# The second spectral layer with rounded operands, and the two real frequency columns merged, in an eight-core Fourier-mixing kernel

## The chip, the cores and the metric

The kernel runs on all 8 cores of one Trainium2 chip. Every core runs the same program on its own data, and no core waits for another. The time is that of the slowest core in device microseconds (us). PE is TensorE, DVE is VectorE, ACT is ScalarE, POOL is GpSimd and SP is SyncE, whose queue issues all DMAs here.

## The reference

```
x: 16 images of 32x32 pixels, 384 channels, float32
v = groupnorm(x)                                   # 32 groups
h = star_scale * relu(v @ w_pw1)**2 + star_bias    # 768 channels
f = rfft2(h)                 # 32 rows x 17 columns of complex numbers
f = f.reshape(8 blocks of 96 channels)
o1 = relu(complex(f @ w1) + b1)                    # layer 1
o2 = softshrink(complex(o1 @ w2) + b2, 0.01)       # layer 2
y = irfft2(o2) + h
x = x + y @ w_pw2
x = x + mixture_of_4_stencil_experts(groupnorm(x)) # gates from pooled means
```

Of the inverse transform `irfft2` only the real part of columns 0 and 16 enters the result; the other 15 columns enter with both parts.

## The kernel before

Each core works through six images in turn (b = 0 to 5): four whose pooled means the gates need, then two of its own, for which it also runs the expert part. One image is a chain of stages on PE, and PE is in order, so each stage starts where the one ahead ends.

- **pw1** (L551 to L553): 16 tiles of 384 columns, each of 9 matmuls. Operands are split into a rounded upper part and a lower part (`xn_hi`, `xn_lo`, `w_pw1_hi`, `w_pw1_lo`, type fp32r), and three products stand for one float32 product. Between them lie the inverse transform of the image before and the first half of the forward transform (L562).
- **layer stage**: the units u = 0 to 8. A unit is two of the eight channel blocks (`PAIRS`) for one half of the frequency columns (`SPLIT`: half 0 is 256 wide, half 1 is 288). In step u, PE runs layer 1 of unit u (L584 for channels 0 to 127 of each block, L594 for the rest, in pairs of 64 output columns), then layer 2 of unit v = u - 1 (L610 over 128 rows, L620 over the remaining two times 64 rows, in pairs). Both use plain float32 operands. Up to u = 4, one or two groups of the forward transform lie in each step.
- ACT takes layer 1 out of PSUM with relu into `mid` (L895). DVE takes layer 2 out with two instructions of softshrink for each of the four results of a unit (L1049, L1053; `shrunk`), in order n = 0 to 31 (n = 4v to 4v + 3), into `mix_soft` or `last_soft`. The next layer 2 waits for the banks that these free.
- The results of blocks 3 and 7 come out on the wrong partitions. SP moves them with three DMAs for each half of the columns and each half m of the channels (`move_last`, L498, "pieces"), once `shrunk` has made them.
- **pw2** (L639 to L641): nine groups of 128 rows (two frequency columns, real and imaginary, 32 rows each; the ninth has one column and 64 rows), each of three products over 6 channel tiles. A group is worked in two parts, m = 0 and m = 1, of nine matmuls. Seven groups go through m = 0 first. `mix_hi` comes from ACT (L902), `mix_lo` from POOL (L1441). DVE adds the bias (`pw2_out`, L1058).
- **inverse columns** (L686, L687, L690): the ninth group and the first share one place, by two narrow matmuls.

DVE and PE meet once more in the stage: the statistics of the image before (`within`, L1094 to L1100) must be through DVE before PE can pass the `group_mean` at L537 in step u = 5, which stands ahead of the L620 part of unit 4. Before the next image's data `xin` is free, SP loads it (1.5 MB in three DMAs, L483) between steps 3 and 5.

Of the kernel before, what the change touches and what calls it, by code (L numbers as in the profile page):

```python
# [28 lines left out]
SPLIT = ((0, H * (WF // 2)), (H * (WF // 2), NF))  # L29
HALF = SPLIT[1][1] - SPLIT[1][0]  # L30
# [9 lines left out]
NP2 = (WF + 1) // 2  # L40
# [22 lines left out]
INV = [(0, 0), (W // 2, 0), (W // 2 - 1, 0), (W // 2 - 1, 1)] + [(f, p) for f in range(1, W // 2 - 1) for p in (0, 1)]  # L63
# [15 lines left out]
def dft_constants(core):  # L79
# [5 lines left out]
    for n, (f, p) in enumerate(INV):  # L85
        a = two_pi * w * f / W
        row_inv[n] = norm * (1 if f in (0, W // 2) else 2) * (np.cos(a) if p == 0 else -np.sin(a))
# [12 lines left out]
    last = np.zeros((P, 2 * H))  # L100
    last[:2 * H] = col_inv(FREQ[-1:], INV[2:4])

# [5 lines left out]
    for e in range(E):  # L108
# [7 lines left out]
        "col_inv0": col_inv(FREQ[:2], INV[:2]),  # L116
        "col_inv": col_inv(FREQ[2:4], INV[4:8]),
        "col_inv_last": last,
# [55 lines left out]
def build(nc, x, w_pw1, star, mlp1_in, mlp2_in, w_pw2, c1w, c1b, clw, clb, c2, gate_w, gate_b, tables, stencils, out, at):  # L174
    with ExitStack() as ctx:
# [9 lines left out]
        pw2_bank = bank[6:8] + bank[0:4] + bank[5:8]  # L185
# [63 lines left out]
        clw_sb = sb("clw_sb", [KK * R, KK, R])  # L249
        pool_in = sb("pool_in", [P, KC, NGATE])  # L250

        def table(name, rows_=P):
# [6 lines left out]
            spec_flat[:, i * C:(i + 1) * C] for i in range(NP2, NP2 + NT)]  # L259
# [10 lines left out]
        taps_out = mix_flat[0:SK, 512:512 + E * NV * KK * R].rearrange("p (e v d o) -> p e v d o", e=E, v=NV, d=KK)  # L270
        xn_place = nc.alloc_sbuf_tensor_at("xn_place", [P, KC, TOK], F32, offset=xn_hi_at)
# [3 lines left out]
        expert_all = nc.alloc_sbuf_tensor_at("expert_all", [SK, OWN * TOK], F32R, offset=spec_at + (NP2 + NT) * C * 4)  # L275
# [6 lines left out]
        bias_rows = nc.alloc_sbuf_tensor_at("bias_rows", [P, 2 * HT, 2, 2, H], F32, offset=hid1_at)  # L282
# [19 lines left out]
        chain1, var1, rstd1, xn_ready = sem("chain1"), sem("var1"), sem("rstd1"), sem("xn_ready")  # L302
        bias2_step, twice_ps = sem("bias2_step"), sem("twice_ps")
# [7 lines left out]
        l1_ps, mid_sb = sem("l1_ps"), sem("mid_sb")  # L311
# [136 lines left out]
        def _(sp):  # L448
# [8 lines left out]
            sp.dma_start(w1[:, :, 0, :], mlp1_in[0:BS].rearrange("p k a o -> p k (a o)")).then_inc(const_in, 16)  # L457
# [74 lines left out]
        def _(pe):  # L532
# [1007 lines left out]
```

## Time and profile before

| | us |
|---|---|
| median of 3 runs | 882.04 (881.96 to 884.28) |
| profiled execution | 885.4 |
| its span on the slowest core (6) | 883.6 |
| spans of the 8 cores | 874.3 to 883.6 |

The profiled execution is one execution of the program. Busy times of matmuls overlap, since they are pipelined: the time that a run of matmuls costs is read from one start to the next. Images 1 to 4 repeat each other to 0.1 us: pw1 starts every 131.07 us. Image 2 stands for them below: its layer stage starts at 338.69 us and its pw2 at 395.51 us.

### The profile page before, as it was taken

Reading aid. Unit: us, or ns where it says so; the run is one execution under the profiler, and the core shown is the slowest. Engines: PE = TensorE matmul, PEld = TensorE weight load, DVE = VectorE, ACT = ScalarE, POOL = GpSimd, SP = SyncE. Lnnn points to the kernel's source line nnn. Section 1 sums busy time; section 2 is a strip of 40 time slices with the busy share of each in tenths; the row PEclk is TensorE's granted clock in tenths of the full one; section 3 lists DMA queues with packets and bytes.
Section 4 is the critical chain, followed back from the end, with each engine's and each line's share of the span. In section 5 each row is a group of like instructions: output and inputs, shape, how many; then the busy total and the mean of one; then the engine's idle time right before and its main releaser. Section 6 shows DMA issues by size and latency. Waiting matters only on the chain.

```text
span 883.6 us, 12839 instructions; the slowest of 8 cores (874.3 to 883.6 us)
## 1 busy us (share of the span) xinstructions
PE 834.2 (94%) x4862; PEld 676.9 (77%) x4862; DVE 537.8 (61%) x1300; ACT 257.5 (29%) x494; POOL 272.3 (31%) x407
## 2 busy tenths in 40 slices
PE   0969999999999999999999999999999999989986
PEld 0966659998659997669997669997669997648952
DVE  4472856366866267866277866277778177752464
ACT  2232332233232233232233232333322333222212
POOL 0351163143233144133243143243242243133000
PEclk9996999999999999999999999999999999999978
DMA  9420100200300200400200401100401100310003
GB/s 238 94 67 7 31 9 20 72 7 14 95 22 15 72 7 14 99 21 21 62 9 17 100 17 42 41 7 20 104 10 42 41 7 20 88 19 17 7 0 143
DMA packets 20001, 38.40 MB, mean 43 GB/s; under 512 B 8516, under 2 KB 9604, under 8 KB 19812
## 3 DMA queue, kind: packets, MB, share of 16 engines
q1 hardware_dynamic: 19940, 37.58, 16.6%
q8 instruction: 40, 0.66, 0.3%
q14 instruction: 21, 0.17, 0.1%
HBM read 24.39 MB, written 3.15 MB: 31 GB/s over the span
## 4 chain that ended last, share of the span: by engine, by line
PE 87%; DVE 7%; DMA 2%; issue 1%; ACT 1%; SPq 1%; POOL 0%; DVEq 0%; ACTq 0%; POOLq 0%
PE bank L584 10%; PE bank L610 9%; PE bank L562 8%; PE bank L639 6%; PE bank L640 6%; PE bank L641 6%; PE bank L551 6%; PE bank L594 6%; PE bank L553 6%; PE bank L552 6%; PE bank L620 5%; PE bank L690 4%; PE bank L713 3%; PE bank L700 2%; PE bank L747 1%; DMA tab<-in_tables 1%
## 5 line engine op out<-in xcount | busy, mean ns | idle before, releaser
L1427 POOL TENSOR_TENSOR hid<-hid 128x384 f32<-128x384 f32 x96 | 86.0, 896 | 223.2 <-ACT hid L869 223.2
L1441 POOL TENSOR_TENSOR mix_lo<-mix_soft,mix_hi 128x512 fp32r<-128x512 f32 (+1 forms) x72 | 95.2, 1355 | 135.0 <-ACT mix_hi L902 135.0
L639 PE MATMUL bank<-w_pw_hi,mix_hi 128*128 128x384 f32 (+1 forms) x324 | 110.7, 342 | 1.0 <-ACT xn_place L923 0.7
L640 PE MATMUL bank<-w_pw_lo,mix_hi 128*128 128x384 f32 (+1 forms) x324 | 109.0, 336 | 0.0
L641 PE MATMUL bank<-w_pw_hi,mix_lo 128*128 128x384 f32 (+1 forms) x324 | 108.9, 336 | 0.0
L551 PE MATMUL bank<-w_pw_hi,xn_hi 128*128 128x384 f32 x288 | 101.9, 354 | 7.2 <-DVE xn_lo L1122 7.2
L610 PE MATMUL bank<-mid,w2x 128*96 128x256 f32 (+1 forms) x384 | 104.9, 407 | 3.9 <-DVE last_soft L1053 2.2
L584 PE MATMUL bank<-spec,w 96*128 96x256 f32 (+1 forms) x384 | 102.2, 411 | 3.4 <-ACT w2y L941 3.4
L553 PE MATMUL bank<-w_pw_hi,xn_lo 128*128 128x384 f32 x288 | 97.8, 340 | 0.0
L552 PE MATMUL bank<-w_pw_lo,xn_hi 128*128 128x384 f32 x288 | 97.7, 339 | 0.0
L584 PEld LDWEIGHTS bank<-spec,w 96*128 96x128 f32 x384 | 71.6, 195 | 25.7 <-issue 13.4
L610 PEld LDWEIGHTS bank<-mid,w2x 128*96 128x96 f32 x384 | 58.2, 165 | 42.7 <-issue 23.5
L1049 DVE SCALAR_TENSOR_TENSOR mix_soft<-bank,above_at,spec 96x256 f32<-96x256 f32 (+1 forms) x144 | 70.3, 488 | 33.5 <-PE bank L620 33.5
L562 PEld LDWEIGHTS bank<-tab,hid 128*128 128x128 f32 x576 | 73.8, 191 | 20.1 <-issue 17.6
L562 PE MATMUL bank<-tab,hid 128*128 128x136 f32 x576 | 83.2, 288 | 4.2 <-DVE mix L1026 4.2
L1014 DVE TENSOR_TENSOR hid<-hid 128x384 f32<-128x384 f32 x48 | 27.8, 580 | 96.2 <-POOL hid L1427 96.2
L869 ACT ACTIVATE hid<-bank 128x384 f32<-128x384 f32 x96 | 47.2, 492 | 134.2 <-PE bank L553 134.2
L441 POOL TENSOR_TENSOR spec<-mix 128x136 f32<-128x136 f32 x72 | 34.3, 497 | 140.5 <-DVE mix L1026 140.5
L1053 DVE SCALAR_TENSOR_TENSOR mix_soft<-bank,below_at,mix_soft 96x256 f32<-96x256 f32 (+1 forms) x144 | 71.6, 497 | 5.1
L895 ACT ACTIVATE mid<-bank,bias1x 128x256 f32<-128x256 f32 (+1 forms) x96 | 46.7, 487 | 87.6 <-PE bank L584 87.6
L1024 DVE TENSOR_TENSOR mix<-bank,mix 128x272 f32<-128x272 f32 x72 | 31.7, 440 | 63.7 <-ACT mix L882 62.5
L639 PEld LDWEIGHTS bank<-w_pw_hi,mix_hi 128*128 128x128 f32 (+1 forms) x324 | 59.0, 182 | 5.1 <-issue 2.5
(168 smaller groups left out, 1322.6 us busy)
## 6 DMA issues: line engine op xcount, KB each, us to landing
xin<-in_x SPq DMA_DIRECT2D x33, 512.0 KB, 6.4
spec<-spec SPq DMA_DIRECT2D x36, 136.0 KB, 2.3
mix_soft<-last_soft SPq DMA_DIRECT2D x36, 72.0 KB, 2.1
mix_soft<-last_soft SPq DMA_DIRECT2D x36, 64.0 KB, 2.7
x_last<-in_x SPq DMA_DIRECT2D x3, 512.0 KB, 6.9
out<-xin SPq DMA_DIRECT2D x6, 256.0 KB, 2.3
out<-x_last SPq DMA_DIRECT2D x6, 256.0 KB, 2.7
hid<-in_w_pw SPq DMA_DIRECT2D x3, 384.0 KB, 13.0
```

The source lines that it names most:

```text
L551: mm(o, hi, w_pw1_hi[:, k, cols], start=(k == 0), stop=False)
L552: mm(o, hi, w_pw1_lo[:, k, cols], start=False, stop=False)
L553: i = mm(o, xn_lo[:, k, t], w_pw1_hi[:, k, cols], start=False, stop=(k == KC - 1))
L562: i = mm(fold_banks(b, tile, parity)[t // 2][:, t % 2 * 2 * NFOLD:(t % 2 + 1) * 2 * NFOLD], hid_m[m][:, 2 * t + 1 - parity, j * P:(j + 1) ...
L584: t = mm(o, w1[:, kb, r, 0:P], spec[:, slot(kb), r, lo:hi], start=(r == 0), stop=(r == 1))
L610: mm(l2_bank[l2_at(n)][0:BS, 0:hi - lo], w2x[:, kb, part * BS:(part + 1) * BS], mid[:, v % 2, i % 2, 0:hi - lo], start=True, stop=False)
L639: mm(o, hi, w_pw2_hi[:, k, :], start=(k == 0), stop=False)
L640: mm(o, hi, w_pw2_lo[:, k, :], start=False, stop=False)
L641: t = mm(o, lo, w_pw2_hi[:, k, :], start=False, stop=(k == 2 * HT - 1))
L1053: v.scalar_tensor_tensor(into, z, below_at[:, kb, part:part + 1], into, ALU.min, ALU.add).then_inc(soft_sb, 1)
L1427: g.tensor_tensor(r, r, r, ALU.mult).then_inc(square_sb, 1)
L1441: g.tensor_tensor(half_of(mix_lo[tile], half), half_of(mix_soft[tile], half), half_of(mix_hi[:, tile], half), ALU.subtract).then_inc(mix_s ...
```

## The change

Layer 2 no longer multiplies float32 operands. ACT writes a rounded copy of each `mid` part (`mid_hi`, 24 more instructions for each image), POOL subtracts it from `mid` in place (`hidden_lo`, 24 more), and PE runs three fp32r products where it ran one float32 product. The weights are split once at the start. The rounded copies lie in the memory of `mix_hi`.

Of frequency columns 0 and 16 only what the inverse needs is kept: after the pieces have landed, DVE forms one complex column of them (`real_columns`, 12 instructions for each m), which takes the place of column 1. pw2 then has eight full groups, and the two narrow matmuls of the inverse become one full one. ACT and POOL start m = 0 one step later, and for m = 1 the upper columns go first. The halves change places: half 0 is 288 wide now, half 1 is 256. The constant bias is sent through w_pw2 twice, since the merged column has another one.

```
-SPLIT = ((0, H * (WF // 2)), (H * (WF // 2), NF))
+SPLIT = ((0, H * (WF // 2 + 1)), (H * (WF // 2 + 1), NF))
-NP2 = (WF + 1) // 2
+NP2 = WF // 2
+OUT_ORDER = tuple(range(NP2 // 2, NP2)) + tuple(range(NP2 // 2))
...
             def layer2_x(b, v, i):
-                mm(l2_bank[l2_at(n)][0:BS, 0:hi - lo], w2x[:, kb, part * BS:(part + 1) * BS], mid[:, v % 2, i % 2, 0:hi - lo],
-                   start=True, stop=False)
+                upper, lower = (a[:, v % 2, i % 2, 0:hi - lo] for a in (mid_hi[v // 4], mid_lo))
+                mm(o, w2x_hi[:, kb, cols], upper, start=True, stop=False)
+                mm(o, w2x_lo[:, kb, cols], upper, start=False, stop=False)
+                mm(o, w2x_hi[:, kb, cols], lower, start=False, stop=False)
...
-                    if not tail and u == 5:
-                        bias_through()
+                    if not tail and u in (5, 6):
+                        bias_through(u - 5)
...
 (ACT, hidden)
+                act.wait_ge(mid_sb, 3 * UNITS * b + c + 1)
+                fn(mid_hi[u // 4][:, u % 2, i, 0:hi - lo], mid[:, u % 2, i, 0:hi - lo], ACT.Copy).then_inc(mid_hi_sb, 1)
...
+            def real_columns(b, m):
+                dve.wait_ge(pieces_moved[0], MOVED * (2 * b + m + 1))
+                for k in range(HT):
+                    both = mix_soft[HT * m + k][:, 0:2]
+                    v.tensor_tensor(parts[:, k, 0], both[:, :, 0], both[:, :, 1], ALU.subtract)
+                    v.tensor_tensor(parts[:, k, 1], both[:, :, 0], both[:, :, 1], ALU.add).then_inc(parts_step, 1)
+                for k in range(HT):
+                    dve.wait_ge(parts_step, HT * (2 * b + m) + k + 1)
+                    to = mix_soft[HT * m + k][:, 1]
+                    v.tensor_tensor(to[:, :, 0:1], parts[:, k, 0, :, 0:1], parts[:, k, 1, :, 0:1], ALU.add)
+                    v.tensor_tensor(to[:, :, 1:H], parts[:, k, 0, :, 1:H], parts[:, k, 1, :, H - 1:0:-1], ALU.add).then_inc(real_sb, 1)
...
 (DVE, steps u; within() stands below this at u == 5)
+                    if u == 5:
+                        real_columns(b, 0)
...
                 for n in range(4 * (UNITS - 1) + 1, 4 * UNITS):
                     shrunk(b, n)
+                real_columns(b, 1)
...
 (POOL)
+            def hidden_lo(b, u):
+                for i in range(3):
+                    pool.wait_ge(mid_hi_sb, 3 * UNITS * b + 3 * u + i + 1)
+                    at_ = (slice(0, P), u % 2, i, slice(0, hi - lo))
+                    g.tensor_tensor(mid_lo[at_], mid[at_], mid_hi[u // 4][at_], ALU.subtract).then_inc(mid_lo_sb, 1)
```

On DVE, at step u = 5 of image 1, the statistics (`gst`) followed the last softshrink of unit 3 at once. Before:

```order
L1049 SCALAR_TENSOR_TENSOR mix_soft_2_58<-bank3,above_at,spec 96x9x32 [waits l2_ps]
L1053 SCALAR_TENSOR_TENSOR mix_soft_2_58<-bank3,below_at,mix_soft_2_58 96x9x32 [waits upper_sb]
L1094 TENSOR_REDUCE gst<-bank4 128x1 [waits gm2_ps]
L1096 TENSOR_SCALAR gst<-mv,gst 128x3 [waits step2]
L1098 TENSOR_TENSOR gst<-gst 128x3 [waits step2]
L1100 SCALAR_TENSOR_TENSOR gst<-gst,mv 128x3 [waits step2]
```

And now, at the same place on DVE (L1081 and L1085 are softshrink, L1092 to L1098 are `real_columns`, and L1141 is the first instruction of the statistics):

```order
L1085 SCALAR_TENSOR_TENSOR mix_soft_2_61<-bank3,below_at,mix_soft_2_61 96x8x32 [waits upper_sb]
L1092 TENSOR_TENSOR spec<-mix_soft_0_59 128x64 [waits pieces_moved_0]
L1093 TENSOR_TENSOR spec<-mix_soft_0_59 128x64
L1092 TENSOR_TENSOR spec<-mix_soft_1_60 128x64
L1093 TENSOR_TENSOR spec<-mix_soft_1_60 128x64
L1092 TENSOR_TENSOR spec<-mix_soft_2_61 128x64
L1093 TENSOR_TENSOR spec<-mix_soft_2_61 128x64
L1097 TENSOR_TENSOR mix_soft_0_59<-spec 128x2 [waits parts_step]
L1098 TENSOR_TENSOR mix_soft_0_59<-spec 128x2x31
L1097 TENSOR_TENSOR mix_soft_1_60<-spec 128x2 [waits parts_step]
L1098 TENSOR_TENSOR mix_soft_1_60<-spec 128x2x31
L1097 TENSOR_TENSOR mix_soft_2_61<-spec 128x2 [waits parts_step]
```

Twelve instructions and a wait for the pieces' DMA now stand ahead of the statistics.

On PE, at the same step, this stood after layer 1 of unit 5. Before:

```order
L610 MATMUL bank5<-mid,w2x 96x256 [waits fold_sb,mid_sb]
L610 MATMUL bank0<-mid,w2x 96x256 [waits soft_sb,mid_sb]
L610 MATMUL bank1<-mid,w2x 96x256 [waits soft_sb,mid_sb]
L610 MATMUL bank2<-mid,w2x 96x256 [waits soft_sb,mid_sb]
L537 MATMUL bank4<-gst,tab 128x3 [waits chain2]
L620 MATMUL bank5<-mid,w2y 96x256 [waits mid_sb]
```

And now:

```order
L632 MATMUL bank2<-mid_hi_1_52,w2x_hi 96x288 [waits soft_sb,mid_lo_sb]
L633 MATMUL bank2<-mid_hi_1_52,w2x_lo 96x288
L634 MATMUL bank2<-mid_lo_49,w2x_hi 96x288
L555 MATMUL bank4<-gst,tab 128x3 [waits chain2]
L645 MATMUL bank5<-mid_hi_1_52,w2y_hi 96x288 [waits mid_lo_sb]
L645 MATMUL bank0<-mid_hi_1_52,w2y_hi 96x288
```

The wait for `chain2` (the end of `within`) keeps its place between the two parts of unit 4, while each float32 product became three.

## Rows read from the trace of the kernel before

**Rows 1.** The page: busy times of PE and the chain that ended last.

```profile
PE 834.2 (94%) x4862; PEld 676.9 (77%) x4862; DVE 537.8 (61%) x1300; ACT 257.5 (29%) x494; POOL 272.3 (31%) x407
...
PE 87%; DVE 7%; DMA 2%; issue 1%; ACT 1%; SPq 1%; POOL 0%; DVEq 0%; ACTq 0%; POOLq 0%
```

**Rows 2.** Timeline of PE (start, length, group): pw1, then layer 2.

```profile
303.32 0.34 PE L552 MATMUL bank<-w_pw_lo,xn_hi 128*128 128x384 f32 x1
303.49 0.34 PE L553 MATMUL bank<-w_pw_hi,xn_lo 128*128 128x384 f32 x1
...
353.57 2.10 PE L610 MATMUL bank<-mid,w2x 128*96 128x288 f32 x8
355.60 1.21 PE L620 MATMUL bank<-mid,w2y 64*96 64x288 f32 x8
356.75 1.19 PE L562 MATMUL bank<-tab,hid 128*128 128x136 f32 x8
```

**Rows 3.** Groups by shape, PE: the ninth group of pw2.

```profile
L641 PE MATMUL bank<-w_pw_hi,mix_lo 128*64 128x384 f32 x36 | 12.1, 337 | 0.0
```

**Rows 4.** Timeline of PE, inverse columns.

```profile
424.22 2.84 PE L690 MATMUL bank<-tab,spec 128*128 128x128 f32 x24
426.90 0.33 PE L686 MATMUL bank<-tab,spec 128*128 128x64 f32 x2
427.16 0.43 PE L687 MATMUL bank<-tab,spec 64*128 64x64 f32 x2
427.52 0.94 PE L690 MATMUL bank<-tab,spec 128*128 128x128 f32 x6
```

**Rows 5.** Busy time by stretch: steps 1 to 4, image 2 (PE, PEld, DVE, ACT, POOL).

```profile
346.50:370.30 23.80, 23.80 (x140) 16.14 (x138) 21.85 (x63) 6.34 (x14) 6.17 (x18) 1.00 0.18 50
```

**Rows 6.** Timeline of DVE, step 5 of image 2.

```profile
375.87 0.15 DVE L1094 TENSOR_REDUCE gst<-bank 128x1 f32<-128x3 f32 x1
...
376.51 0.16 DVE L1100 SCALAR_TENSOR_TENSOR gst<-gst,mv 128x3 f32<-128x3 f32 x1
```

**Rows 7.** Timeline of PE, step 5 of image 2.

```profile
377.41 0.28 PE L537 MATMUL bank<-gst,tab 128*128 128x3 f32 x2
377.62 0.68 PE L620 MATMUL bank<-mid,w2y 64*96 64x256 f32 x4
```

**Rows 8.** Timeline of ACT: first use of the pieces, images 2, 1, 5.

```profile
376.90 1.15 ACT L902 ACTIVATE mix_hi<-mix_soft 128x512 fp32r<-128x512 f32 x2 [0.68 <-DMA mix_soft<-last_soft]
...
246.66 1.15 ACT L902 ACTIVATE mix_hi<-mix_soft 128x512 fp32r<-128x512 f32 x2 [1.50 <-DMA mix_soft<-last_soft]
...
776.67 1.15 ACT L902 ACTIVATE mix_hi<-mix_soft 128x512 fp32r<-128x512 f32 x2 [5.92 <-DMA mix_soft<-last_soft]
```

**Rows 9.** Timeline of PE, end of the layer stage of image 2.

```profile
390.00 1.11 PE L620 MATMUL bank<-mid,w2y 64*96 64x256 f32 x8
...
392.83 0.70 PE L610 MATMUL bank<-mid,w2x 128*96 128x288 f32 x2 [0.21 <-DVE mix_soft L1053]
...
395.51 0.44 PE L639 MATMUL bank<-w_pw_hi,mix_hi 128*128 128x384 f32 x1
```

**Rows 10.** Timeline of PE, step 6 of image 5.

```profile
778.75 1.08 PE L594 MATMUL bank<-spec,w 96*64 96x256 f32 x8 [3.57 <-ACT mid L895]
```

**Rows 11.** Busy time by stretch, image 5; 0.80 is the granted TensorE clock.

```profile
775.00:783.00 8.00, 4.43 (x16) 2.54 (x16) 1.57 (x5) 4.58 (x9) 5.62 (x5) 0.80 0.06 13
```

**Rows 12.** Timeline of DVE, short operations of the fold.

```profile
348.02 0.22 DVE L443 TENSOR_TENSOR spec<-mix 128x68 f32<-128x68 f32 x1
348.16 0.22 DVE L444 TENSOR_TENSOR spec<-mix 128x68 f32<-128x68 f32 x1
```

**Rows 13.** Groups by shape on ACT, POOL and PE (busy us, mean ns, idle before).

```profile
L895 ACT ACTIVATE mid<-bank,bias1x 128x288 f32<-128x288 f32 x48 | 24.1, 501 | 60.4 <-PE bank L584 60.4
...
L1441 POOL TENSOR_TENSOR mix_lo<-mix_soft,mix_hi 128x512 fp32r<-128x512 f32 x36 | 45.3, 1287 | 121.7 <-ACT mix_hi L902 121.7
...
L628 PE MATMUL bank<-xn_place,bias_rows 128*128 128x384 f32 x12 | 4.0, 486 | 0.0
```

More of the change, by code:

```diff
@@ L62 @@
 FREQ = [0, W // 2] + list(range(1, W // 2))
[L63 removed]
+INV = [(0, 0), (W // 2, 0)] + [(f, p) for f in range(1, W // 2) for p in (0, 1)]
 NFOLD = WF * RT
@@ L99, in dft_constants @@
     average = (group[:, None] == group[None, :]) * (GROUPS / C)
-    last = np.zeros((P, 2 * H))
-    last[:2 * H] = col_inv(FREQ[-1:], INV[2:4])
+    first = np.zeros((2, 2, H, H, 4))
+    for which in range(2):
+        first[0, which, :, :, which] = cos + sin
+    first[1, :, :, :, 2:4] = col_inv(FREQ[2:3], INV[2:4]).reshape(2, H, H, 2)
     pick = np.zeros((P, OWN, E))
@@ L258, in build @@
         spectrum_out, regrouped = [spec_flat[:, i * C:(i + 1) * C] for i in range(NP2)], [
-            spec_flat[:, i * C:(i + 1) * C] for i in range(NP2, NP2 + NT)]
+            spec_flat[:, i * C:(i + 1) * C] for i in range(NP2 + 1, NP2 + 1 + NT)]
+        parts = spec_flat[:, 2 * NF:2 * NF + HT * 4 * H].rearrange("p (k s a n) -> p k s a n", k=HT, s=2, a=2)
         fold_table_sb = table("fold")
@@ L598, in layer2_x @@
             def layer2_x(b, v, i):
-                kb, half, part = item(4 * v + i)
+                n = 4 * v + i
+                kb, half, part = item(n)
                 lo, hi = SPLIT[half]
-                pe.wait_ge(mid_sb, 3 * UNITS * b + 3 * v + i % 2 + 1)
-                n = 4 * v + i
+                pe.wait_ge(mid_lo_sb, 3 * UNITS * b + 3 * v + i % 2 + 1)
+                if n == 0 and b == 0:
+                    pe.wait_ge(w2_sb, 2)
                 if freed_by(n) >= 0:
@@ L623, in bias_through @@
-            def bias_through():
-                pe.wait_ge(bias2_step, 2)
+                pe.wait_ge(mid_lo_sb, 3 * UNITS * b + 3 * v + 3)
+                for part in range(2):
+                    cols = slice(part * BS, (part + 1) * BS)
+                    for a, (w, src) in enumerate(((w2y_hi, mid_hi[v // 4]), (w2y_lo, mid_hi[v // 4]), (w2y_hi, mid_lo))):
+                        for i in range(2):
+                            rows_ = slice(i * YB, (i + 1) * YB)
+                            t = mm(l2_bank[l2_at(4 * v + 2 * part + i)][0:BS, 0:hi - lo], w[rows_, v // 2, cols],
+                                   src[rows_, v % 2, 2, 0:hi - lo], start=False, stop=(a == 2))
+                            if a == 2:
+                                t.then_inc(l2_ps, 1)
@@ L1297, in iteration @@
                         layer2_bias_rows()
-                    if not tail and u == 6:
-                        bias_carried()
+                    if not tail and u in (6, 7):
+                        bias_carried(u - 6)
                     if tail:
@@ L1465, in iteration @@
                         fold_odd(b, tile)
[L1466 to L1474 removed]
+                hidden_lo(b, 0)
+                for u in range(1, UNITS):
+                    if 2 <= u <= HT + 1:
+                        fold_odd(b, HT + u - 2)
+                    if tail and u == 7:
+                        rstd(b - 1, var2, rstd2)
+                    hidden_lo(b, u)
+                    if not tail and u >= 5:
+                        for k in range(2 * (u - 5), 2 * (u - 4)):
+                            w_pw2_rest(k)
+                    if u in (2 + 4, 3 + 4) and u < UNITS:
+                        mixed_lo(b, u - 4)
+                mixed_lo(b, UNITS - 1)
                 mixed_lo(b, UNITS - 2)
[L1476 removed]
                 if more:
```

182 lines of the change are left out of this document (96 added, 86 removed).

## The prediction

> **What bounds the kernel now.** Start with the page's busy times and its chain of work [rows 1]: PE is busy 94% of the span and holds 87% of the chain, DVE 7%. So a microsecond taken from PE counts, as long as nothing else is late at the next meeting point. Next look at the timeline of PE for the price of one matmul from start to start [rows 2]. Then look at who is nearly late. In steps 1 to 4 of the layer stage PE has no gap in 23.80 us, but DVE has 21.85 us of work in them too [rows 5]: PE cannot gain much there before DVE is the bound. At the end of the stage, layer 2 of unit 7 already steps at DVE's pace, 0.21 us idle each [rows 9]. And at step 5 DVE's statistics end at 376.51 + 0.16 = 376.67 us, while PE arrives at 377.41 us [rows 6, 7]: 0.74 us to spare. That place decides this case. I count from the profiled execution (885.4 us, span 883.6 us), which is 3.4 us above the median; differences go onto the median, 882.0 us.
>
> **Layer 2 on PE.** A float32 unit of 288 columns costs 355.60 - 353.57 = 2.03 us for its four L610 products and 356.75 - 355.60 = 1.15 us for the L620 part [rows 2], 3.18 us. An fp32r product of 384 columns costs 303.49 - 303.32 = 0.17 us (0.173 over many). Scaled by width, and with some fixed cost left, I take 0.132 us for 288 and 0.119 us for 256 columns. Twelve are 1.58 us. The L620 part runs two row halves at once (eight records in 1.15 us, where L610 needs 2.03 us for eight of the same width), and I let that hold for fp32r: six slots of 0.132 us, and the 0.18 us that its two ends cost now, are 0.97 us. So 3.18 becomes 2.55 us, and by the same sum 2.83 (scaled by width) becomes 2.3 us for 256 columns. Four units of each: 4.7 us less per image (4 x 0.63 and 4 x 0.54). No row shows an fp32r product narrower than 384 columns or one in row halves: the bounds are 0.115 us and 0.173 us for one, with 0.78 us more per unit if the halves run one after the other.
>
> **pw2 and the inverse.** The ninth group has 64 rows and costs as much per matmul (337 ns, as the others' 336 to 342) [rows 3]. Two parts of nine fall away: 18 x 0.173 = 3.1 us per image. In the inverse, the pair L686, L687 costs 427.52 - 426.90 = 0.62 us, and 24 records of L690 take 426.90 - 424.22 = 2.68 us, 0.11 each [rows 4]. One full product is 0.22 us, so three times 0.40 us: 1.2 us per image. Nothing else has to be faster for these two, since DVE's last `pw2_out` are ready about as early.
>
> **What ACT and POOL get.** ACT's copies (24 per image, about 0.45 us beside the relu's 0.50 us) fit: three relus and three copies are 2.9 us in a unit of over 5 us. POOL's subtractions are 0.72 to 0.9 us each (1287 ns for 512 columns) [rows 13], three per unit, and end about 5 us after layer 1 of their unit starts; layer 2 of the unit needs them about 8 us after, in the last unit 5.4 us after. Hidden. But `mix_lo` for the upper columns of m = 0, which pw2 needs first, now comes last on POOL: at step 6 it has 2.3 + 3.8 us of work in 5.5 us. I find it ready 0 to 1 us after PE wants it, and take 0.3 us per image. Without that cover it would cost up to 1.8 us.
>
> **What DVE gets, and where.** `real_columns` is twelve short operations. The fold's come 0.14 us apart [rows 12]; with a wait between the two halves and the small ones a little dearer I take 1.9 us (1.5 to 2.8). For m = 1 it lies beside pw2's first 10.9 us. For m = 0 it stands ahead of the statistics, and behind a DMA. Image 2, step by step:
> - In steps 1 to 4 PE could gain 4 x 0.58 = 2.3 us. The transforms and the banks of layer 2 wait for DVE, whose work does not shrink, so I count 1.1 us: unit 3 ends at 371.3 us.
> - PE runs layer 1 of unit 5 (256 columns now, 2.9 us) and the first part of unit 4 (1.6 us): it is at the statistics at 375.8 us, earlier than 377.41 us.
> - DVE began the statistics, right behind softshrink n = 15, at 375.87 us [rows 6]; 1.1 us earlier, at about 374.8 us, it now waits for the pieces. ACT's first use of them shows when they land: 376.90 us, the end of its idle time [rows 8], because the load of `xin` is in the queues ahead of them. The three issues that carry them follow DVE and POOL and move 0.65 us ahead: 376.25 us.
> - `real_columns` to 378.15 us, the statistics (0.8 us) [rows 6] to 378.95 us, `group_mean`, and the L620 part starts at about 379.4 us instead of 377.62 us. PE has been idle for 3.3 us.
> - In image 1 ACT's idle time was 1.50 us where image 2 has 0.68 us [rows 8]. I take the pieces of images 1 to 4 as 0.5 us later than image 2's on average, so 2.3 us are lost up to this point.
> - From there to pw2: 395.51 - 377.62 = 17.9 us before [rows 7, 9]. Now 10.9 us to the L620 part of unit 6, and from there 5.0 us (5.5 us before, 390.00 to 395.51, most of it DVE's pace) [rows 9]: 15.9 us, 2.0 us less.
>
> **The clock.** In image 5 PE is idle for 3.57 us for the same late pieces [rows 10], and in that stretch the granted clock is 0.80 on average [rows 11]: of 8 us some 3.2 us ran at 1.2 GHz instead of 2.4 GHz. PE's new idle of 3 to 4 us comes in every image from 1 to 5. I count 3.4 to 6.8 us at half clock after each, 1.7 to 3.4 us of PE's time, and take 2.2 us. The Trainium skill ("TensorE: Matmul & The Clock Gate", section "HAM oscillation — how this bites in real kernels") speaks against the change here: a loop whose every turn holds a long enough wait of PE throttles it anew in every turn. By that rule each of the five stalls costs its half-clock stretch; without it none does, and that is a rival below.
>
> **The sum.** Images 1 to 4: stage end +2.3 - 2.0 + 2.2 + 0.3 = +2.8 us, pw2 -3.1, inverse -1.2: -1.5 us each, -6.0 us. Image 0 has no statistics to wait for, and its pieces are early: layer 2 -3.6, pw2 and inverse -4.3, a second pass of the bias (L628, 4.0 us of PE) [rows 13] +4.0, POOL's w_pw2 parts in its way +1.0, one weight copy less ahead of layer 1 -0.7: -3.6 us. Image 5: its pieces land 5.2 us later than image 2's (5.92 against 0.68 us of idle) [rows 8]. Before, this cost PE 3.57 us and a slow stretch at step 6; now it costs about 8 us of idle at step 5 and a slow stretch: +3.3 us, less 4.3 us: -1.0 us. Together -10.6 us: **871.5 us** on the median (875 us for an execution like the profiled one).
>
> **Rivals.**
> - The clock stays up: the stalls (3.3 us) are a little shorter than the one of image 5 (3.57 us) [rows 10], and that such a stall is enough rests on this one place. Then 5 x 2.2 us come back: 860.5 us.
> - Slower, by one mechanism: the fp32r products of layer 2 do not get cheaper with fewer columns than pw1's 384. At 0.173 us a unit costs 2.08 + 1.22 = 3.3 us, more than before. In steps 1 to 4 the wait at the statistics swallows it, but the four units behind it count, 1.0 us each against my 2.3 to 2.55, and image 0 in full: 3.5 us per image, 892 us. The kernel is slower than before from about 0.15 us per product on. For it: each fp32r product costs 0.013 us more than its columns explain. Against: the loads of 96 weight columns are smaller than pw1's of 128.
> - DVE and the DMA are later than I count: `real_columns` at 2.8 us and pieces another 1 us late cost 1.9 us in each of five images: 881 us, no change. For it: these operations touch two columns in rows far apart, which no row prices. Against: the fold's are hardly wider and take 0.22 us [rows 12].
> - PE alone decides and every wait is hidden: 6 x 9.0 - 4.0 = 50 us less, 832 us. Against it is the place on DVE above, for which I see no cover.
> - That the merge does not do what it says I leave out: the eight groups and single product stand in the order of the program.
>
> **How the numbers follow.** Forecast 0.50, clock stays up 0.18, fp32r no cheaper 0.12, DVE and DMA later 0.15, PE alone 0.05. The range of 8 in 10 runs from 857 us (the second case with 0.115 us per product) to 886 us (the third case and part of the way to the slower one). A measurement can tell 0.3%, 2.6 us. Faster: 0.50 + 0.18 + 0.05 and a third of the third case, 0.78; within: 0.09, from the third case; slower: 0.13.
>
> **What would show it.** Right: in step 5 of images 1 to 5 PE is idle 3 to 4 us ahead of `group_mean`, released by DVE's statistics, and DVE was idle just before `real_columns`, released by the pieces' DMA; granted clock under 1 in the layer stages of images 1 to 4; layer 2 units of 2.3 and 2.6 us; 16 parts in pw2; the narrow matmuls gone. Wrong: units of layer 2 over 2.9 us; row halves of the second part starting one after the other; a full clock; a wait of over 1 us at the first matmul of pw2, which would make POOL the bound; pieces landing before DVE's n = 15.

## The result, and the profile after

| | before | after |
|---|---|---|
| median of 11 runs | 884.1 | 880.4 |
| profiled execution (span) | 885.4 (883.6) | 878.8 (876.6) |
| mean span of its eight cores | 878.8 | 872.1 |

The ratio is 0.9955 (0.9939 to 0.9971): 4.0 us less, where 10.6 us were forecast. It comes from runs in which no die was slowed, as do all ratios and the times beside them below; of the kernel before there were none beside the last two experiments, so only their stages are read.

The page of the changed kernel, busy times and chain [rows 1]:

```profile
PE 807.9 (92%) x5114; PEld 693.1 (79%) x5114; DVE 566.0 (65%) x1442; ACT 316.4 (36%) x639; POOL 374.9 (43%) x551
...
PE 74%; DVE 16%; DMA 4%; issue 1%; ACT 1%; POOL 1%; SPq 1%; DVEq 0%; ACTq 0%
```

PE has 26 us less to do and holds 74% of the chain instead of 87%. DVE went from 7 to 16%, the DMA from 2 to 4%. The spans and granted clocks of four cores:

```profile
core 2: 876.6 us, clock 0.953
...
core 5: 865.3 us, clock 0.961
core 6: 865.1 us, clock 0.968
core 7: 875.2 us, clock 0.951
```

Before, the clock was 0.979 to 0.984 on every core. Now it is 0.951 to 0.968, and the two short cores have the higher values. Layer 2 on core 2 in image 2, PE's timeline (start, length, group) [rows 2]; the twelve full products begin at 350.14 us, the products in row halves at 351.73 us:

```profile
346.04 2.11 PE L602 MATMUL bank<-spec,w 96*128 96x288 f32 x8
...
350.14 0.37 PE L632 MATMUL bank<-mid_hi,w2x_hi 128*96 128x256 f32 x1
350.35 0.28 PE L633 MATMUL bank<-mid_hi,w2x_lo 128*96 128x256 f32 x1
350.46 0.28 PE L634 MATMUL bank<-mid_lo,w2x_hi 128*96 128x256 f32 x1
...
351.73 0.36 PE L645 MATMUL bank<-mid_hi,w2y_hi 64*96 64x256 f32 x2
...
352.60 1.19 PE L580 MATMUL bank<-tab,hid 128*128 128x136 f32 x8
```

A product of 256 columns costs 0.117 us, and 0.131 us with 288 columns, close to the forecast; the row halves do run two at once (x2). A unit costs 2.46 us instead of 2.83 us. The first product of each part takes 0.2 us, so the unit gives 0.37 us and not 0.54 us. Now step 5 of image 1 on the same core. DVE [rows 6]:

```profile
240.56 0.48 DVE L1085 SCALAR_TENSOR_TENSOR mix_soft<-bank,below_at,mix_soft 96x256 f32<-96x256 f32 x1
240.96 0.52 DVE L1092 TENSOR_TENSOR spec<-mix_soft 128x64 f32<-128x64 f32 x1
241.40 0.21 DVE L1093 TENSOR_TENSOR spec<-mix_soft 128x64 f32<-128x64 f32 x1
241.53 0.21 DVE L1092 TENSOR_TENSOR spec<-mix_soft 128x64 f32<-128x64 f32 x1
241.67 0.77 DVE L1093 TENSOR_TENSOR spec<-mix_soft 128x64 f32<-128x64 f32 x1
...
243.25 0.15 DVE L1141 TENSOR_REDUCE gst<-bank 128x1 f32<-128x3 f32 x1
...
243.89 0.16 DVE L1147 SCALAR_TENSOR_TENSOR gst<-gst,mv 128x3 f32<-128x3 f32 x1
```

PE [rows 7]:

```profile
242.04 0.29 PE L634 MATMUL bank<-mid_lo,w2x_hi 128*96 128x288 f32 x1
244.10 0.38 PE L555 MATMUL bank<-gst,tab 128*128 128x3 f32 x2 [1.77 <-DVE gst L1147]
244.42 0.38 PE L645 MATMUL bank<-mid_hi,w2y_hi 64*96 64x288 f32 x2
...
245.57 4.21 PE L602 MATMUL bank<-spec,w 96*128 96x288 f32 x8
```

Here the pieces had landed already: `real_columns` (L1092 to L1098) follows the last softshrink at once. Its twelve instructions take 2.3 us (240.96 to 243.25 us), the statistics 0.8 us, and PE idles for 1.77 us. In 19 of the 32 cases (8 cores, images 1 to 4) DVE did wait for the pieces, for 0.1 to 2.4 us, and the instructions then took 1.4 to 2.1 us. Now the clock, by the windows of this stretch (after the PE, PEld, DVE, ACT and POOL columns the granted clock, the DMA share and GB/s):

```profile
244.00:248.00 4.00, 3.90 (x19) 2.97 (x20) 2.85 (x7) 0.10 (x1) 0.00 (x0) 0.64 0.00 0
248.00:252.00 4.00, 4.00 (x13) 1.62 (x12) 1.11 (x4) 1.84 (x5) 1.58 (x2) 0.50 0.00 0
252.00:256.00 4.00, 4.00 (x25) 3.56 (x26) 0.43 (x1) 2.45 (x5) 3.00 (x3) 0.58 0.00 0
256.00:260.00 4.00, 4.00 (x25) 2.99 (x26) 3.47 (x9) 2.81 (x7) 3.58 (x6) 1.00 0.00 0
```

PE runs at 1.2 GHz (0.50) for 10.2 us: eight products of L602 take 4.21 us there, and 2.11 us at 346.04 us at the full clock. In image 2 the same core idles for 2.31 us at the same place, keeps 2.4 GHz for the next 16 us, and then has 3.4 us at half clock at the end of the stage. The stage is 61.3 us long in the first case and 57.5 us in the second. Image 5, DVE and then PE [rows 10, 11]:

```profile
759.91 0.48 DVE L1085 SCALAR_TENSOR_TENSOR mix_soft<-bank,below_at,mix_soft 96x256 f32<-96x256 f32 x1
766.58 0.23 DVE L1092 TENSOR_TENSOR spec<-mix_soft 128x64 f32<-128x64 f32 x1 [6.20 <-DMA mix_soft<-spec]
```

```profile
768.88 0.59 PE L555 MATMUL bank<-gst,tab 128*128 128x3 f32 x2 [7.21 <-DVE gst L1147]
...
771.08 4.21 PE L602 MATMUL bank<-spec,w 96*128 96x288 f32 x8
```

The table adds up where the time went, in us, as the mean of the eight cores of the two profiled executions:

| | before | after | difference |
|---|---|---|---|
| image 0: stage / pw2 + inverse | 67.2 / 35.5 | 67.9 / 30.9 | +0.7 / -4.6 |
| images 1 to 4, each: stage | 56.9 | 59.6 | +2.7 |
| of it up to the L645 part of unit 4 | 38.9 | 40.2 | +1.3 |
| images 1 to 4, each: pw2 | 29.1 | 26.2 | -2.9 |
| images 1 to 4, each: inverse | 6.6 | 5.1 | -1.5 |
| image 5: stage | 65.6 | 73.8 | +8.2 |
| of it up to the L645 part of unit 4 | 38.9 | 45.0 | +6.1 |
| image 5: pw2 | 29.4 | 26.6 | -2.8 |
| time at half clock, per core | 34.9 | 77.4 | +42.5 |

Images 1 to 4 gain 1.8 us each, image 0 gains 4.4 us with its start, and image 5 loses 4.8 us. The mean of the cores falls by 6.7 us in this pair and by some 4 us over the runs counted (876.1 to 871.8 us), since the profiled execution of before was a long one.

### The profile page after: what moved, and what is told of

It reads as the page before. It is cut to its first block, busy times and chain, and to the rows that moved or that the text cites. A ratio compares the mean times of both kernels' runs of the same rounds, so it can differ in the third digit from the quotient of the medians.

```text
span 876.6 us, 13763 instructions; the slowest of 8 cores (865.1 to 876.6 us)
## 1 busy us (share of the span) xinstructions
PE 807.9 (92%) x5114; PEld 693.1 (79%) x5114; DVE 566.0 (65%) x1442; ACT 316.4 (36%) x639; POOL 374.9 (43%) x551
## 4 chain that ended last, share of the span: by engine, by line
PE 74%; DVE 16%; DMA 4%; issue 1%; ACT 1%; POOL 1%; SPq 1%; DVEq 0%; ACTq 0%
PE bank L602 8%; PE bank L580 6%; PE bank L667 6%; PE bank L569 6%; PE bank L570 6%; PE bank L571 6%; PE bank L668 6%; PE bank L669 6%; PE bank L612 4%; PE bank L712 4%; PE bank L645 3%; PE bank L736 3%; DMA mix_soft<-spec 3%; DVE mix_soft L1085 2%; DVE mix_soft L1081 2%; PE bank L723 2%
## 5 line engine op out<-in xcount | busy, mean ns | idle before, releaser
L1497 POOL TENSOR_TENSOR mid_lo<-mid,mid_hi 128x288 fp32r<-128x288 f32 (+1 forms) x144 | 109.3, 776 | 76.9 <-ACT mid_hi L920 75.4
L1504 POOL TENSOR_TENSOR mix_lo<-mix_soft,mix_hi 128x512 fp32r<-128x512 f32 x72 | 91.1, 1299 | 55.7 <-ACT mix_hi L931 55.7
L602 PE MATMUL bank<-spec,w 96*128 96x288 f32 (+1 forms) x384 | 108.3, 429 | 2.7 <-ACT spec L969 2.7
L667 PE MATMUL bank<-w_pw_hi,mix_hi 128*128 128x384 f32 x288 | 99.7, 346 | 1.6 <-ACT xn_place L952 0.8
L668 PE MATMUL bank<-w_pw_lo,mix_hi 128*128 128x384 f32 x288 | 97.7, 339 | 0.0
L669 PE MATMUL bank<-w_pw_hi,mix_lo 128*128 128x384 f32 x288 | 97.6, 339 | 0.0
L1081 DVE SCALAR_TENSOR_TENSOR mix_soft<-bank,bias,spec 96x288 f32<-96x288 f32 (+1 forms) x144 | 70.2, 488 | 35.8 <-PE bank L645 35.7
L602 PEld LDWEIGHTS bank<-spec,w 96*128 96x128 f32 x384 | 75.0, 205 | 23.2 <-issue 9.3
L580 PEld LDWEIGHTS bank<-tab,hid 128*128 128x128 f32 x576 | 73.9, 192 | 16.3 <-issue 13.7
L632 PE MATMUL bank<-mid_hi,w2x_hi 128*96 128x288 f32 (+1 forms) x192 | 63.3, 330 | 13.3 <-DVE spec L1085 8.5
L1085 DVE SCALAR_TENSOR_TENSOR mix_soft<-bank,below_at,mix_soft 96x288 f32<-96x288 f32 (+1 forms) x144 | 71.6, 497 | 5.1
L920 ACT ACTIVATE mid_hi<-mid 128x288 fp32r<-128x288 f32 (+1 forms) x144 | 62.0, 430 | 4.6
```

The lines of the kernel that those rows point to most:

```text
L580: i = mm(fold_banks(b, tile, parity)[t // 2][:, t % 2 * 2 * NFOLD:(t % 2 + 1) * 2 * NFOLD], hid_m[m][:, 2 * t + 1 - parity, j * P:(j + 1) ...
L602: t = mm(o, w1_of[r][:, kb, 0:P], spec[:, slot(kb), r, lo:hi], start=(r == 0), stop=(r == 1))
L667: mm(o, hi, w_pw2_hi[:, k, :], start=(k == 0), stop=False)
L668: mm(o, hi, w_pw2_lo[:, k, :], start=False, stop=False)
L669: t = mm(o, lo, w_pw2_hi[:, k, :], start=False, stop=(k == 2 * HT - 1))
L1081: v.scalar_tensor_tensor(into, z, above_at[:, kb, part:part + 1], spec[:, slot(kb), part, lo:hi].rearrange("p (f n) -> p f n", n=H), ALU.m ...
```

## The experiments

Theory A: the merge pays 4.5 us in each image and loses much of it in step 5, since `real_columns` stands ahead of the statistics. PE idles there, and the idle time brings a stretch at half clock. Rival B: the rounding and its feeding (ACT, POOL, DVE's pace) bound the stage whatever stands there. Rival A2: not the instructions, but the late landing of the pieces makes DVE late.

### The statistics first

```
-                    if u == 5:
-                        real_columns(b, 0)
...
                             within(b - 1, gm2_ps, small_bank, step2, chain2)
+                    if u == 5:
+                        real_columns(b, 0)
```

> The twelve instructions of real_columns for m = 0, with their wait for the pieces, stand behind the statistics in step 5 instead of ahead of them. Theory A (their place ahead of the statistics idles PE, and each idle time then costs a stretch at half clock in about half of the cases): the 2.2 us of PE idle ahead of group_mean go in images 1 to 4 and the stages fall from 57 to 62 us to about 55 us; in image 5 DVE still waits for the pieces, so some 3 to 5 us of idle stay there. About 855 us. Theory B (the two extra products and their feeding by ACT and POOL, or DVE's own pace, bound the stage whatever the order): within 3 us of the changed kernel's 880.4 us.

Measured: 0.964 (0.958 to 0.970) of before, 851 us. On core 2 in image 1, DVE and then PE:

```profile
241.37 0.16 DVE L1147 SCALAR_TENSOR_TENSOR gst<-gst,mv 128x3 f32<-128x3 f32 x1
242.54 0.23 DVE L1092 TENSOR_TENSOR spec<-mix_soft 128x64 f32<-128x64 f32 x1 [1.01 <-DMA mix_soft<-spec]
...
243.84 0.22 DVE L1098 TENSOR_TENSOR mix_soft<-spec 128x62 f32<-128x62 f32 x1
243.98 0.51 DVE L1081 SCALAR_TENSOR_TENSOR mix_soft<-bank,bias,spec 96x288 f32<-96x288 f32 x1
```

```profile
241.95 0.28 PE L555 MATMUL bank<-gst,tab 128*128 128x3 f32 x2
242.16 0.38 PE L645 MATMUL bank<-mid_hi,w2y_hi 64*96 64x288 f32 x2
```

PE no longer idles there. DVE waits 1.01 us for the pieces, and PE does not wait for it behind them. The stages of images 1 to 4 are 54.5 to 55.7 us on all cores. In image 5 the stage is still 67.6 us in the mean: DVE waits for the pieces behind the statistics (5.98 us on core 2), and PE for DVE. Theory A holds, rival B falls as the cause of the loss: the same instructions, placed behind 0.8 us of other work, give 29 us.

### One step later

```
-                    if u == 5:
-                        real_columns(b, 0)
...
                             variance(b - 1, gv2_ps, small_bank, var2)
+                    if u == 6:
+                        real_columns(b, 0)
```

> real_columns for m = 0 one step later still, behind the softshrink of unit 4 and the second part of the statistics. Theory A: as with the statistics first in images 1 to 4, and in image 5 the pieces have 4 us more to land, so its idle time shrinks too: 850 us. If the late copies of mix_hi and mix_lo become the bound instead, PE waits at the first matmul of pw2 by 1 us or more and the time is 857 us or more. Theory B: within 3 us of 880.4 us.

Measured: 0.967 (0.963 to 0.971), 852.8 to 854.6 us. Image 5's stage falls to 65.0 us, but images 1 to 4 take 56.2 us in the mean, 1.4 us more than with the statistics first. `mix_hi` of m = 0 waits for `real_columns` (ACT idles for 1.80 us ahead of it in image 2), stands ahead of unit 7's `mid` on ACT, and passes its delay on: in image 1 PE waits for `mid` at L612, and in image 3 it waits 0.69 us more at the first product of pw2, for `mix_lo` of POOL.

```profile
251.24 1.08 PE L612 MATMUL bank<-spec,w 96*64 96x256 f32 x8 [0.52 <-ACT mid L918]
```

The expected 850 us was missed by 4 us: the cover on ACT and POOL was thinner than I had counted.

### The loads behind the pieces

```
+                for tile in range(HT + 1, 2 * HT):
+                    move_spectrum(b, tile)
+                move_last(b, 0)
                 if more and b > 0:
                     sp.wait_ge(bn2, 2 * KC * b)
                     load(b + 1, xin, x_front)
-                for tile in range(HT + 1, 2 * HT):
-                    move_spectrum(b, tile)
                 if not more:
                     load(b, x_last, x_again)
-                for m in range(2):
-                    move_last(b, m)
+                move_last(b, 1)
```

> real_columns stays ahead of the statistics; only SP's order changes: the load of the next image (1.5 MB), and in image 5 of x_last, stands behind the pieces of m = 0. Theory A1 (the instructions themselves and the statistics are enough to idle PE by some 2.2 us, the pieces' lateness adds only in image 5): images 1 to 4 lose at most 0.5 us each and keep their half-clock stretches, image 5 gains 5 to 8 us: about 873 us. Theory A2 (the late landing of the pieces is what makes DVE late): the idle times go in all five images and the time falls to about 855 us.

Measured: 0.989 (0.984 to 0.994), 873.5 us. Image 5's stage falls from 73.8 to 67.0 us. In images 1 to 5 PE idles for 1.7 to 1.8 us on every core, though DVE waits for nothing:

```profile
244.46 0.38 PE L555 MATMUL bank<-gst,tab 128*128 128x3 f32 x2 [1.78 <-DVE gst L1147]
```

So rival A2 falls for images 1 to 4 and holds for image 5. Their lateness had cost images 1 to 4 only 0.25 us in the mean (40.2 against 39.95 us up to the L645 part): now the instructions start earlier, but lie beside POOL's subtractions and take 2.3 us in every case.

### Both

The edits of the first and of the third experiment together.

> Statistics ahead of real_columns, and the loads behind the pieces of m = 0. The stages of images 1 to 4 stay at 54.6 us as with the statistics first alone (851 us); in image 5 the pieces no longer hold DVE, and its stage falls from 67.6 us to about 62 us. Theory A: 846 us. If image 5 is held by something else (the expert part's work on DVE), 850 us or more.

Measured: 0.956 (0.952 to 0.961), 845.3 us. The stages of images 1 to 4 are 54.8 us in the mean, that of image 5 is 63.1 us (62 expected). This version beats both kernels, by 35 us the changed one.

```profile
PE 788.1 (94%) x5114; PEld 680.8 (81%) x5114; DVE 567.4 (67%) x1442; ACT 316.4 (38%) x639; POOL 375.7 (45%) x551
...
PE 77%; DVE 16%; POOL 2%; issue 1%; ACT 1%; DMA 1%; SPq 0%; DVEq 0%; ACTq 0%; POOLq 0%
```

PE is busy for 19.8 us less than in the changed kernel with the same 5114 instructions. Core 2, which the page shows both times, spends 39.8 us at half clock instead of 84.3 us, and half of that difference is 22 us.

### The rounding alone

Only layer 2 is in three products; the halves are 288 and 256 wide and `mix_hi` starts in step 6 as in the change. The rest is as before:

```
-NP2 = WF // 2
-OUT_ORDER = tuple(range(NP2 // 2, NP2)) + tuple(range(NP2 // 2))
+NP2 = (WF + 1) // 2
...
-                    if u == 5:
-                        real_columns(b, 0)
...
-                    if not tail and u in (5, 6):
-                        bias_through(u - 5)
+                    if not tail and u == 5:
+                        bias_through()
```

> The rounded layer 2 alone: nine groups in pw2, two narrow matmuls in the inverse, one pass of the bias, no real_columns. Theory A: no wait of PE at the statistics, layer 2 units of 2.7 and 2.4 us instead of 3.2 and 2.9 us, so 2 to 3 us less in each image: 866 us, below the full change. If the rounding itself costs what it gives (ACT and POOL late, DVE's pace), 880 to 884 us.

Measured: 873.7 us twice, 10 us below before's. The layer stages are 54.7 us in images 1 to 3 (-2.1 us), 63.9 us in image 0 (-3.3 us) and 63.5 us in image 5 (-2.1 us), and PE does not wait at the statistics. With 2.0 us in image 4 that would be 14 us. Some 6 us come back in image 4, where pw2 grows from 29.7 to 35.4 us: PE waits for the gates.

```profile
663.72 0.69 PE L664 MATMUL bank<-w_pw_hi,mix_hi 128*128 128x384 f32 x1 [3.65 <-DVE gate_sb L1231]
```

DVE's gate operations on 16 elements are stretched there, while POOL makes `mix_lo`:

```profile
652.69 0.34 DVE L1207 TENSOR_TENSOR gate_tmp<-gate_tmp,tab 4x16 f32<-4x16 f32 x1
653.06 1.36 DVE L1208 TENSOR_TENSOR gate_tmp<-gate_tmp 4x16 f32<-4x16 f32 x1
654.46 0.16 DVE L1209 TENSOR_REDUCE gate_tmp<-gate_tmp 4x4 f32<-4x16 f32 x1
```

### The merge alone, in its place and with the statistics first

Float32 layer 2 as before, the merge as in the change:

```
-                mm(o, w2x_hi[:, kb, cols], upper, start=True, stop=False)
-                mm(o, w2x_lo[:, kb, cols], upper, start=False, stop=False)
-                mm(o, w2x_hi[:, kb, cols], lower, start=False, stop=False)
+                mm(o, w2x[:, kb, cols], mid[:, v % 2, i % 2, 0:hi - lo], start=True, stop=False)
```

> The merged columns alone: float32 layer 2 as before, eight groups, real_columns in step 5 ahead of the statistics. Theory A: DVE reaches real_columns 0.7 us later than in the full change, so PE's idle time ahead of group_mean is 1.5 us instead of 2.2 us, and its half-clock stretches are rarer or absent; pw2 and the inverse give 4.7 us in each image, and the second pass of the bias costs 4 us once: 876 us without half-clock stretches, 887 us with them in each image. Against the 851 us of the statistics first, the merge would thus be worth little in this place.

Measured: 0.989 (0.985 to 0.993), 871.6 to 875.0 us. PE arrives later, and idles for only 0.5 us:

```profile
247.42 0.38 PE L554 MATMUL bank<-gst,tab 128*128 128x3 f32 x2 [0.48 <-DVE gst L1132]
```

In 28 of the 32 cases (8 cores, images 1 to 4) the idle time is 0.5 to 1.1 us, and none of them has a half-clock stretch; of the other four (1.9 to 3.2 us) two have one.

With the edit of the first experiment added:

> The merged columns alone, with the statistics ahead of real_columns. Theory A: no idle time ahead of group_mean, stages of images 1 to 4 at 56.8 us as before, 4.7 us less in pw2 and the inverse of each image, 4 us more in image 0: 862 us, so that the two parts of the change add up (11 us for the rounding, 21 us for the merge, 32 us for both). If DVE's twelve instructions and the wait hold back softshrink of unit 4, 868 us or more.

Measured: 0.973 (0.969 to 0.977), 860.0 us. So on one base: rounding 10 us, merge 24 us, both with the statistics first 32 us. They nearly add up, in part by chance: the 6 us of wait for the gates are lost only with the rounding alone, and the wait for the pieces in image 5 (some 4 us) only with both. In the order of the change they do not: 10 us and 10 us alone, 4 us together. Where the pieces are not late, PE idles for 0.5 us at the statistics with the merge alone, and for 1.8 us with the rounding added. The traces show two causes. PE arrives 1.15 us earlier at the statistics (37.85 against 39.0 us into the stage), and DVE only 0.7 us earlier at `real_columns` (36.5 against 37.2 us): 0.4 us. And the twelve instructions take 2.3 us beside POOL's subtractions instead of 1.4 us: 0.9 us, the larger part. `real_columns` and the statistics with the merge alone, DVE on core 2 in image 1 (L1077 to L1083 are `real_columns` there), against 240.96 and 243.25 us above:

```profile
245.13 0.21 DVE L1077 TENSOR_TENSOR spec<-mix_soft 128x64 f32<-128x64 f32 x1
...
246.55 0.15 DVE L1126 TENSOR_REDUCE gst<-bank 128x1 f32<-128x3 f32 x1
```

### The idle time without the change

Kernel before, with five unused reductions on DVE:

```
+                            for k in range(5):
+                                v.tensor_reduce(spec_flat[:, 2 * NF + k:2 * NF + k + 1], spec_flat[:, 4 * NF:4 * NF + 512], AX.X, ALU.add)
                             within(b - 1, gm2_ps, small_bank, step2, chain2)
```

> The kernel before, with five reductions of 512 columns more on DVE (about 3 us, results unused) ahead of the statistics in step 5 of images 1 to 5. Nothing else is changed. PE should idle about 2.3 us there. If such an idle time alone brings a stretch at half clock in about half of the cases, as in the changed kernel, the stage grows by 2.3 us in some images and by about 7 us in others, and the time is 900 to 910 us. If the half-clock stretches come from the changed kernel's own mix of products, every stage grows by 2.3 us and the time is 895 us.

Measured: 1.039 (1.033 to 1.045), 915.4 to 922.7 us, beyond the expected 900 to 910 us. The idle time is 3.2 to 4.6 us in images 1 to 4, since the statistics behind the reductions take 1.9 to 3.3 us instead of 0.8 us; on core 2 a stretch of POOL's `mix_lo` lies beside them. All 32 of these cases have a half-clock stretch of 3.4 to 13.7 us. In image 5 the statistics keep their 0.8 us and the idle time is 2.1 us, and all eight cores have a stretch there too. Image 2 of core 2, PE and the windows:

```profile
384.56 0.39 PE L537 MATMUL bank<-gst,tab 128*128 128x3 f32 x2 [3.24 <-DVE gst L1100]
```

```profile
384.00:388.00 4.00, 3.44 (x15) 2.45 (x16) 2.78 (x8) 0.00 (x0) 0.29 (x1) 0.71 0.00 0
388.00:392.00 4.00, 4.00 (x14) 2.04 (x13) 1.33 (x4) 1.15 (x3) 0.00 (x0) 0.50 0.02 4
```

The stage is 65.2 us here instead of 56.8 us. The long stretches behind the wait thus need only the idle time and not the new products.

The new products bring short ones of their own, though. In the version with the statistics first, PE waits for DVE's softshrink ahead of three products of unit 7, 0.4 us each, and a half-clock stretch of 3.4 us begins there in 10 of the 32 stages of images 1 to 4, without any wait at the statistics. One is in image 4 of core 2, where the granted clock was 1.00 before:

```profile
629.89 0.33 PE L632 MATMUL bank<-mid_hi,w2x_hi 128*96 128x256 f32 x1 [0.41 <-DVE spec L1085]
```

```profile
630.00:634.00 4.00, 4.00 (x25) 3.53 (x26) 2.86 (x11) 0.30 (x1) 0.47 (x1) 0.57 0.24 55
```

The rounding alone has 8 of them, the version with both repairs 9 and the changed kernel 12. No version with float32 in layer 2 has one. They lengthen such a stage by 0.3 to 1.0 us; what decides whether one comes is not shown.

### Half of the instructions ahead

On top of the third experiment; `ahead` picks the loop over L1092 and L1093 or the one over L1097 and L1098.

```
                     if u == 5:
-                        real_columns(b, 0)
+                        real_columns(b, 0, ahead=True)
+                    if u == 6:
+                        real_columns(b, 0, ahead=False)
```

> As with the load behind the pieces (873.5 us), but only the first six of the twelve instructions stand ahead of the statistics; the other six follow one step later. The first six take 1.7 us there, the other six 0.6 us, so the idle time of PE ahead of group_mean falls from 1.8 us to about 1.2 us. The idle time itself gives 0.6 us for each of five images, 3 us: 870 us if the half-clock stretches stay as frequent. If an idle time this short brings none (those of 0.5 to 1.1 us in the run with the merged columns alone brought none), four images give up to 4.8 us more each in the cores that had them: 855 us.

Measured: 858.6 and 862.8 us. The idle time is 1.1 to 1.2 us in all 40 cases, as expected, and 2 of them have a half-clock stretch, where 27 of 40 had one at 1.7 to 1.8 us. The stages of images 1 to 3 fall to 56.0 to 56.5 us (59.8, 58.2 and 60.7 us in the run with only the loads moved). 0.6 us less idle time gives 2.2 to 4.7 us.

### One pass of the bias

```
-                    if not tail and u in (5, 6):
-                        bias_through(u - 5)
+                    if not tail and u == 5:
+                        bias_through(0)
...
-                v.tensor_tensor(spectrum_out[i], pw2_bank[j][:, 0:C], twice_bias[:, i == 0], ALU.add).then_inc(pw2_sb, 1)
+                v.tensor_tensor(spectrum_out[i], pw2_bank[j][:, 0:C], twice_bias[:, 0], ALU.add).then_inc(pw2_sb, 1)
```

> The changed kernel with the second pass of the bias left out (the merged column gets the bias of the others, so its results are those of a part of the computation left out). PE has six products of 384 float32 columns less in step 6 of image 0. By the pass of the kernel before, 4.0 us less: 876 us, with image 0's stage at 64 us instead of 68 us. If another engine is late there anyway, less.

Measured: 885.2 and 885.6 us, where 876 us were expected. Image 0's stage is 66.7 us and not 64 us, and its pw2 takes 28.2 us. PE, core 0:

```profile
129.64 0.29 PE L645 MATMUL bank<-mid_lo,w2y_hi 64*96 64x256 f32 x2
132.92 0.66 PE L667 MATMUL bank<-w_pw_hi,mix_hi 128*128 128x384 f32 x1 [3.00 <-POOL mix_lo L1504]
```

PE gets through layer 2 earlier and waits 3.00 us for POOL (0.54 us in the changed kernel). The second pass lies mostly in the shadow of POOL, and its 4.0 us of PE are not 4.0 us of time.

## Why the prediction failed, point by point

- **fp32r prices of layer 2**: close in the product (0.117 and 0.131 us against 0.119 and 0.132 us), and right in the row halves. The unit was mis-sized: the first product of each part costs 0.2 us, so four units of each width give 3.3 us and not 4.7 us.
- **pw2 and the inverse**: -2.9 and -1.5 us against -3.1 and -1.2 us, close. The 0.3 us for a late `mix_lo` did not come in images 1 to 5, where PE does not wait at the first product of pw2; in image 0 it waits 0.5 us on seven cores.
- **The wait at the statistics**: right in its place and order. The idle time was 1.7 to 2.2 us in most cases, not 3.3 us, and up to the L645 part 1.3 us were lost, not 2.3 us. PE arrived 37.85 us into the stage and not 37.1 us, with two waits of 0.4 us for DVE in unit 3 behind it, and the statistics ended at 39.8 us and not at 40.3 us. The pieces were late in 19 of the 32 cases, and this cost only 0.25 us in the mean: the instructions were dearer than the 1.9 us counted where POOL worked beside them (2.3 us), and cheaper where it did not (1.4 us), so those that started late were short. That POOL's new work would slow DVE's was no term of the sum.
- **The clock**: behind the wait, 19 of the 32 stages had a half-clock stretch. One of 10.2 us costs 4.6 us (core 7: 61.2 us in image 1 and 56.6 us in image 2, after idle times of 1.7 and 1.8 us). At half their length these stretches are 2.7 us per image in the mean against 2.2 us: the term was counted as a small loss everywhere, and is a large one in some stages. The short stretches at the end of the stage were no term. The Trainium skill ("TensorE: Matmul & The Clock Gate", section "HAM oscillation — how this bites in real kernels") says that a loop whose every turn holds a long enough wait throttles PE anew in every turn; the trace agrees for 19 of 32 waits here, and for all 32 of the longer ones where DVE work was added to the kernel before. Together images 1 to 4 gave -1.8 us each against -1.5 us, partly since the errors of the two last points cancel.
- **Image 5: the step that failed.** "Before, this cost PE 3.57 us and a slow stretch at step 6; now it costs about 8 us of idle at step 5 and a slow stretch: +3.3 us." The idle time came (5.1 to 7.8 us, +6.1 us up to the L645 part), but nothing was given back behind it: that part took 26.7 us before and 28.7 us after. The +3.3 us stood without terms of its own, and three things were mis-sized. First, the 3.57 us of wait to be given back are core 6's; the mean of the cores was 2.0 us, and two of them waited under 0.4 us. Second, with that wait gone PE waited elsewhere. In image 5, DVE prepares the input of the expert part (L1174, 3.5 us and more) ahead of the softshrink that unit 7 needs, and PE idles 1.5 to 2.1 us there on six cores of the changed kernel, and 2.1 us on all cores of the version with both repairs. That version, with no wait at the statistics, still needs 25.2 us for the part, only 1.5 us less than before. Its rows, DVE and PE on core 0:

```profile
750.29 3.51 DVE L1174 TENSOR_SCALAR xn_place<-xin,gst 128x1024 f32<-128x1024 f32 x3 [0.29 <-POOL gst L1514]
```

```profile
754.92 0.33 PE L632 MATMUL bank<-mid_hi,w2x_hi 128*96 128x256 f32 x1 [2.14 <-DVE spec L1085]
```

Third, the clock: the slow stretch was not the one of before. From L645 to pw2 PE ran at half clock for 13.1 us in the mean of the cores, where it had been 3.4 us; one stretch at the wait was up to 17.1 us long. With both repairs it is 4.7 us in the same part. In all +8.2 us in place of +3.3 us, and image 5 as a whole +4.8 us in place of -1.0 us: 5.8 us too much, of the 6.6 us that are missing from the forecast gain. The other images gave 1.9 us more than forecast, and the profiled execution of before was 2.7 us longer in the mean of its cores than twelve others, by which the pair shows more gain than the runs.
- **The bias**: image 0's stage +0.7 us, as summed. But the 4.0 us of PE were mostly cover for POOL.
- **Rivals**: "the clock stays up" and "PE alone decides" are ruled out for this order, and "fp32r no cheaper" by 0.117 us per product. The rival of DVE and the DMA (881 us) came nearest in the number, by a part of its mechanism: the pieces were late, but their lateness cost much only in image 5, and `real_columns` never took its 2.8 us.

## What to carry to other kernels

Before work is put on a helper engine, look what stands behind it in that engine's queue and who waits for it: twelve instructions of 0.2 us cost 29 us here because a barrier of PE lay behind them. Look also which engine works beside it at that time: here the subtractions of one change made the instructions of the other 0.9 us longer, just ahead of the barrier. If PE becomes faster, every point at which it already meets another engine with 0.7 us to spare becomes a wait. Price a wait of PE with its clock: an idle time that returns in every image can cost more by the half-clock stretch behind it than by itself, and shortening it a little can be enough.

## What the runs showed of the hardware

- **Length of the wait and the clock.** At this one place in the program: idle 0.5 to 1.2 us, 2 half-clock stretches in 68 cases; 1.7 to 1.8 us, 27 in 40; with DVE work added to the kernel before, 8 in 8 at 2.1 us and 32 in 32 at 3.2 us and more. The merge alone had 2 in 4 at 1.9 to 3.2 us, and 8 in 8 at 3.3 to 5.7 us in image 5. Between two executions of the same stage, with the same idle time, the clock drops in one and not in the other.
- **DVE beside POOL.** `real_columns`' operations on 64 columns took 0.21 us, but the two at 240.96 and 241.67 us (above) took 0.52 and 0.77 us. POOL's timeline at that time:

```profile
239.74 1.65 POOL L1497 TENSOR_TENSOR mid_lo<-mid,mid_hi 128x256 fp32r<-128x256 f32 x2 [2.32 <-ACT mid_hi L920]
241.62 0.73 POOL L1497 TENSOR_TENSOR mid_lo<-mid,mid_hi 128x256 fp32r<-128x256 f32 x1 [0.23 <-ACT mid_hi L920]
```

POOL's instructions end at 241.39 and 242.35 us, and DVE's at 241.48 and 242.44 us: each began while POOL was at work and ended just behind it. So the new subtractions on POOL made the new instructions on DVE dearer by 0.9 us, and the gate operations of the rounding alone up to 1.36 us long instead of 0.15 us. Softshrink, with one operand in PSUM, kept its 0.48 us in the same stretch. The Trainium skill ("SBUF — State Buffer", section "SBUF: two separate sides") describes this as a pair of ports that one of the two engines holds for a whole instruction, against a DVE operation with two inputs in SBUF; the trace agrees, with the two ends 0.09 us behind POOL's.
